# Gathers of a mixture-of-experts combine tied to expert steps, and a rearranged final LayerNorm

### Which function is being tuned?

```python
x = _layernorm(x + attn_blocks(x))
x = _layernorm(x + cross_attention(x, ctx, mask))
# third block, a decoder layer
xn = _rmsnorm(x, gamma1)
attn_out = causal_attention(xn) + xn
an = _rmsnorm(attn_out, gamma2)
shared = gelu(an @ sh_w1 + sh_b1) @ sh_w2 + sh_b2
aff = softmax(an @ router_w + router_b)            # 31 experts
topv, topi = top_k(aff, 3)
gates = sum(one_hot(topi) * topv)
h = gelu(einsum('bsd,edh->besh', an, re_w1) + re_b1)
routed = einsum('bse,besh,ehd->bsd', gates, h, re_w2) + gates @ re_b2
out = _layernorm(x + shared + routed + an + attn_out)
```

### What was edited?

- Every gather now waits on `m_a`, the count of finished steps. The gates of the 36 gathers are spread over 30 steps, six gathers for five steps. The first 24 gathers need the stores of only the first 14 slot batches and read only that part of `slot_out`, and the last 12 wait for all 17. The first gather also waits until the hidden matmuls of the last slot batch are done.
- The pieces of GpSimd's inverse root for groups 0 and 1 run after all gathers. The roots of groups 2 and 3 are made by ScalarE (Sqrt) and VectorE (reciprocal and a multiply).
- The last `combine` is moved one step earlier. The last dense step writes its four output tiles to four PSUM banks, and is added tile by tile, with the statistics of each tile between the adds.

```diff
-                         DENSE_K + 26: 6, DENSE_K + 28: 7, DENSE_K + 30: 8}
+                         DENSE_K + 26: 6, DENSE_K + 28: 7, DENSE_K + 29: 8}
...
+        EARLY_BATCHES = -(-(3 * SA + E) // 4)
+        GATHER_FROM = SLOT_K + EARLY_BATCHES + 1
...
+        LAST_BANK = (bank[2 + (len(STEPS) - 1) % 2], bank[4], bank[5], bank[6])
+        LAST_ORDER = (("add", 0), ("rstd", 2), ("negmean", 2), ("add", 1), ("add", 2), ("add", 3), ("rstd", 3), ("negmean", 3))
+        LAST_DONE = {what: i + 1 for i, what in enumerate(LAST_ORDER)}
...
             def gather(g, j):
                 for i in range(g * TPG, (g + 1) * TPG):
-                    pool.indirect_dma_start(out=yg[:, j, i, :], out_offset=None, in_=slot_out,
+                    pool.wait_ge(m_a, GATHER_FROM + (12 * g + 4 * j + i % TPG) * 5 // 6)
+                    pool.indirect_dma_start(out=yg[:, j, i, :], out_offset=None, in_=slot_out[0:EARLY_BATCHES * TPG * 128, :] if g < 2 else slot_out,
...
-            for r in range(3):
-                pool.wait_ge(t_s[r], 16 * len(range(r, NBATCH, 3)))
...
+            for r in range(3):
+                pool.wait_ge(t_s[r], 16 * len(range(r, EARLY_BATCHES, 3)))
+            pool.wait_ge(m_h, SLOT_K + NBATCH)
             for g in range(2):
                 for j in range(3):
                     gather(g, j)
-            last_root(0, 0)
+            for r in range(3):
+                pool.wait_ge(t_s[r], 16 * len(range(r, NBATCH, 3)))
             for j in range(3):
                 gather(2, j)
-            for i, g in enumerate(NORMS[1:]):
-                last_root(i + 1, g)
+            for i in range(2):
+                last_root(i, NORMS[i])
...
+                if i < 2:
+                    act.wait_ge(s_rs, NG + 2 * i + 2)
+                else:
+                    act.wait_ge(l_a, LAST_DONE["negmean", i])
...
+            def last_deviation(i, g):
+                act.wait_ge(s_mv, NG + i + 1)
+                act.activation(sdev[:, i - 2, :], mv[:, g, :, 1], ACT.Sqrt, bias=eps_o[:, 0:1]).then_inc(s_ss, 1)
+
+            act.activation(sdev[:, 2, :], eps_o[:, 0:TPG], ACT.Sqrt)
             for i, g in enumerate(NORMS):
+                if i >= 2:
+                    last_deviation(i, g)
                 last_apply(i, g, range(TPG) if i < 3 else range(2, TPG))
...
+            def last_rstd(i, g):
+                dve.wait_ge(s_ss, NG + i - 1)
+                nc.vector.reciprocal(rstd[:, g, :], sdev[:, i - 2, :]).then_inc(l_a, 1)
+                dve.wait_ge(l_a, LAST_DONE["rstd", i])
+                nc.vector.scalar_tensor_tensor(mneg[:, g, :], mv[:, g, :, 0], -1.0, rstd[:, g, :], ALU.mult, ALU.mult)\
+                    .then_inc(l_a, 1)
+
+            def last_add(q):
+                k = len(STEPS) - 1
+                n = (NG - 1) * TPG + q
+                dve.wait_ge(m_a, k)
+                dve.wait_ge(m_y, k + q + 1)
+                nc.vector.scalar_tensor_tensor(res[:, n, :], LAST_BANK[q][:, 0:D], gate[:, n, STEPS[k][1]:STEPS[k][1] + 1],
+                                               res[:, n, :], ALU.mult, ALU.add).then_inc(l_a, 1)
+
+            def last_tile_stats(q):
+                dve.wait_ge(l_a, LAST_DONE["add", q])
+                nc.vector.bn_stats(st[:, NG - 1, q, :], res[:, (NG - 1) * TPG + q, :]).then_inc(s_st, 1)
+
+            for k in range(1, len(STEPS) - 1):
...
-            dve.wait_ge(m_a, len(STEPS))
-            last_stats(3, 3)
-            dve.wait_ge(s_rs, NG + 2 * 3 + 1)
+            last_add(0)
+            last_rstd(2, 2)
+            last_add(1)
+            last_tile_stats(0)
+            last_add(2)
+            last_tile_stats(1)
+            last_add(3)
+            last_tile_stats(2)
+            last_tile_stats(3)
+            last_moments(3, 3)
+            last_rstd(3, 3)
...
-                        last = nc.tensor.matmul(bank[2 + p][:, i * D:(i + 1) * D], h, we2[:, :] if e == E else experts[:, e, 1, :],
-                                                start=True, stop=True)
+                        dst = LAST_BANK[i][:, 0:D] if k == len(STEPS) - 1 else bank[2 + p][:, i * D:(i + 1) * D]
+                        last = nc.tensor.matmul(dst, h, we2[:, :] if e == E else experts[:, e, 1, :], start=True, stop=True)
+                        if k == len(STEPS) - 1 and i < TPG - 1:
+                            last.then_inc(m_y, 1)
```

More of the change, by code:

```diff
@@ L177, in program @@
         ssm = sb("ssm", [128, 2, NT])
+        sdev = ssm[:, 0, 0:3 * TPG].rearrange("p (g t) -> p g t", t=TPG)
         sse = sb("sse", [128, 2, NT])
@@ L341, in program @@
         s_vbb = sem("v_bias_loaded")
-        s_ss = sem("square_sums_done")
+        s_ss = sem("square_sums_then_last_deviations_done")
         s_rms = sem("rms_steps_done")
@@ L380, in program @@
         m_y = sem("expert_output_done")
+        l_a = sem("last_vector_step_done")
         m_a = sem("expert_output_added")
@@ L1317, in last_apply @@
             def last_apply(i, g, tiles):
-                act.wait_ge(s_rs, NG + 2 * i + 2)
+                if i < 2:
+                    act.wait_ge(s_rs, NG + 2 * i + 2)
+                else:
+                    act.wait_ge(l_a, LAST_DONE["negmean", i])
                 for q in tiles:
@@ L1841, in last_stats, with last_moments @@
                     nc.vector.bn_stats(st[:, g, q, :], res[:, g * TPG + q, :]).then_inc(s_st, 1)
+                last_moments(i, g)
+            def last_moments(i, g):
                 dve.wait_ge(s_st, TPG * (NG + i) + TPG)
@@ L1845, in last_stats @@
                 last.then_inc(s_mv, 1)
-            for k in range(1, len(STEPS)):
+            def last_rstd(i, g):
[15 more added lines that the diff above has]
+            for k in range(1, len(STEPS) - 1):
                 if slot_batch(k + 2) is not None:
```

### Where does the old version spend its time?

How to read it: one execution, slowest core, us unless ns; L and a number is a source line. 1 busy time by engine, 2 the same in 40 slices (tenths; PEclk the granted TensorE clock), 3 DMA queues, 4 the chain that set the end, 5 groups by cost and what they waited for, 6 DMA issues and landing times.

```text
span 903.2 us, 17391 instructions
## 1 busy us (share of the span) xinstructions
PE 803.7 (89%) x5325; PEld 531.4 (59%) x5325; DVE 689.0 (76%) x2494; ACT 572.8 (63%) x1445; POOL 561.5 (62%) x638
## 2 busy tenths in 40 slices
PE   5899999998789999999899999999988889893864
PEld 2344444444567677775466766766665568881643
DVE  4788888888879888899788599689949835651756
ACT  3678877884689999997566475476535653540324
POOL 5888888887641333333777496577969786437151
PEclk9899999999999999999999999999999999997888
DMA  8300000000051111001222122212222444532011
GB/s 235 109 1 0 1 1 0 1 1 0 1 135 54 54 53 43 2 2 48 53 69 68 48 55 65 68 40 59 76 59 59 132 150 132 174 108 53 4 36 47
DMA packets 57851, 51.88 MB, mean 57 GB/s; under 512 B 11586, under 2 KB 43042, under 8 KB 57762
## 3 DMA queue, kind: packets, MB, share of 16 engines
q1 hardware_dynamic: 55394, 46.05, 18.4%
q0 software_dynamic: 2304, 4.72, 1.8%
q10 hardware_dynamic: 64, 0.02, 0.0%
HBM read 21.66 MB, written 12.32 MB: 38 GB/s over the span
## 4 chain that ended last, share of the span: by engine, by line
PE 50%; POOL 19%; DVE 13%; issue 8%; ACT 5%; another core or an unknown queue 4%; ACTq 0%; DVEq 0%; POOLq 0%
PE psum L2028 5%; PE psum L2199 4%; DVE area L1482 4%; PE psum L2061 4%; POOL area L970 4%; PE psum L2045 3%; PE psum L2336 3%; PE psum L2355 3%; PE psum L2394 3%; PE psum L2087 3%; POOL area L879 3%; PE psum L2258 3%; PE psum L2372 2%; POOL slot_in L958 2%
## 5 line engine op out<-in xcount | busy, mean ns | idle before, releaser
L970 POOL TENSOR_TENSOR area<-area,rinv 128x512 f32<-128x512 f32 x64 | 94.2, 1472 | 69.2 <-DVE rinv L1803 68.8
L1275 ACT ACTIVATE area<-area,negmax 128x128 f32<-128x128 f32 (+1 forms) x256 | 112.8, 444 | 17.9 <-DVE negmax L1482 17.0
L1122 ACT ACTIVATE area<-area,negmax 128x256 f32<-128x256 f32 x256 | 108.8, 505 | 0.3
L1482 DVE CUSTOM_DVE_ANT_0 area<-psum,area 128x256 f32<-128x256 f32 x256 | 93.2, 420 | 17.6 <-PE psum L2013 16.8
L1470 DVE SCALAR_TENSOR_TENSOR area<-psum,ccol,cs 128x512 f32<-128x512 f32 x128 | 89.4, 740 | 21.1 <-PE psum L2061 20.9
L1482 DVE CUSTOM_DVE_ANT_0 area<-psum,maskc 128x128 f32<-128x128 f32 (+1 forms) x256 | 75.8, 351 | 9.8 <-issue 5.5
L2028 PE MATMUL psum<-ident,area 128*128 128x128 f32 x512 | 70.9, 279 | 9.1 <-DVE area L1522 7.6
L2061 PE MATMUL psum<-area,qkw 128*128 128x512 f32 x128 | 71.7, 642 | 7.7 <-DVE area L1470 5.0
L1777 DVE SCALAR_TENSOR_TENSOR ntok<-psum,gate,ntok 128x128 f32<-128x128 f32 x140 | 39.4, 343 | 44.8 <-remote 30.5
L2028 PEld LDWEIGHTS psum<-ident,area 128*128 128x128 f32 x512 | 56.9, 142 | 18.5 <-issue 11.1
L1265 ACT ACTIVATE area<-psum 128x512 f32<-128x512 f32 x32 | 19.1, 597 | 75.6 <-PE psum L2394 67.5
(11 more groups left out here) (308 smaller groups left out, 2120.5 us busy)
## 6 DMA issues: line engine op xcount, KB each, us to landing
area<-area SPq DMA_DIRECT2D x256, 64.0 KB
slot_out<-area SPq DMA_DIRECT2D x17, 256.0 KB, 2.3
area<-slot_in SPq DMA_DIRECT2D x8, 512.0 KB, 4.1
slot_in<-gate SPq DMA_DIRECT2D x5, 768.0 KB, 4.6
area<-in_L_ffn_re_w SPq DMA_DIRECT2D x14, 256.0 KB
area<-in_mask_BxSxS_ik SPq DMA_DIRECT2D x8, 256.0 KB, 3.6
area<-in_L_attn_W SPq DMA_DIRECT2D x5, 256.0 KB, 6.1
area<-in_x SPq DMA_DIRECT2D x4, 256.0 KB, 3.5
```

The costliest lines, as they stand in the source:

```text
L970: pool.tensor_tensor(p4, p4, rinv[:, u % 4, 0:4].unsqueeze(2).to_broadcast([128, 4, w]), ALU.mult)\
L1122: last = act.activation(P[:, n % 4, r, mm, :], P[:, n % 4, r, mm, :], ACT.Exp, bias=negmax[:, n % 4, r, mm:mm + 1], scale=-1.0)
L1275: last = act.activation(Pc[:, u % 4, r, mm, 0:w], Pc[:, u % 4, r, mm, 0:w], ACT.Exp, bias=negmax[:, u % 4, r, mm:mm + 1], scale=-1.0, accu ...
L1482: return nc.vector.tensor_tensor_reduce(out=dst, in0=scores, in1=mask, scale=1.0, scalar=HIGHEST, op0=ALU.add, op1=ALU.min, accum_out=low)
```

### How fast was the old version?

| | kernel before |
|---|---|
| time, median of 3 | 904.88 us |
| profiled execution, time | 905.01 us |
| its span | 903.2 us |
| TensorE busy | 803.7 us (89%) |
| VectorE busy | 689.0 us (76%) |
| ScalarE busy | 572.8 us (63%) |
| GpSimd busy | 561.5 us (62%) |
| mean granted TensorE clock | 0.967 of full |
| TensorE busy, 820 to 840 us | 5.25 of 20 us, granted clock 0.59 |
| TensorE busy, 840 to 860 us | 20.00 of 20 us, granted clock 0.92 |
| TensorE busy, 860 to 880 us | 12.65 of 20 us, granted clock 0.84 |

### What did the forecast say?

The prediction took TensorE to set the dense steps' pace, 1.75 us each, except in two stretches beside the gathers. From 904.9 us it took 23 for the stretches and 0.5 for the end: about 881.5 us, range 871 to 896.

### What happened to the run time?

The edit saved 3.2% of the run time.

The kernel after takes 876.0 us (median of 4 runs, 875.06 to 876.24). Beside it, the kernel before took 904.76 us (4 runs, 903.38 to 906.44). The ratio is 0.968, with a 95% interval of 0.967 to 0.970, so the change makes the kernel 28.8 us faster. The forecast was 881.5 us, with a range of 871 to 896.

A forecast was written before the change was run, and what follows sets the result against it.

The forecast's parts named there:

- two stretches beside the bursts: Dense steps, 813.88 to 842.36 and 862.04 to 881.44 us, beside GpSimd's bursts of 24 and 12 gathers: 32 us lost.
- 9 of 32 us: Dense steps: a few waits of 2 to 3 us replace the long ones, some 9 us left, a gain of 23.
- engines out of instructions: Dense steps: VectorE and ScalarE wait, once 11.21 us, because their instruction fetches come late behind the gathers.
- one gather every 1.46 us: Dense steps: gates put six gathers in five steps of 1.75 us, hardly sparser than one every 1.25.
- starved steps also stop the gathers: Dense steps: when an engine starves, steps and gathers stop, so the late fetch can land; part of the 23 us gain.
- 0.5 us to the roots on ScalarE and VectorE: At the end, a Sqrt and a reciprocal replace GpSimd's root, whose power is 1.01 us: 0.5 us gained.
- The forecast's rival: Gather traffic delays each fetch: stalls over all 30 steps, late gathers hold up the last combines, 912 us; chance slower 0.08.

The follow-up runs named there:

- the runs with multiplies: The kernel after, three or six one-column GpSimd multiplies ahead of each gather in place of its wait on a step: 874.3 us with three, 888.8 us with six.

### Why was the prediction right in its time, and where its reasons were wrong?

**Main cause.** The kernel became 28.8 us faster. A dense step is one expert on 512 tokens: a hidden matmul, a gelu on ScalarE, output matmuls and an add on VectorE. From the first to the last of the 32 gelus the kernel gained 28.4 us, because GpSimd no longer issues long runs of gathers back to back; the end gained another 2.6, and 2.1 us were lost ahead of the dense steps, in code that is the same. While GpSimd issues one gather every 1.25 us, ScalarE and VectorE learn later and later that TensorE has finished. These are two rows of the timeline before, a hidden matmul and the gelu that needs it, and then the chain ahead of that gelu:

```profile
815.61 1.02 PE L2336 MATMUL psum<-area 128*128 128x512 f32 x2
...
837.79 0.69 ACT L1253 ACTIVATE area<-psum,b1T 128x512 f32<-128x512 f32 x1 [16.15 <-remote]
```
```profile
832.90 4.88 another core or an unknown queue
837.77 0.02 issue
837.79 0.70 ACT area L1253
```

The matmul ended at 816.6 in the trace, and its semaphore was raised at 837.77, 21 us later. With the waits of the gathers on finished steps taken out again, and the rest of the change kept, the kernel took 908.0 us and its dense steps 93.7 us. With these waits replaced by a fixed pause on GpSimd that mostly sets one gather every 1.62 us, it took 874.3 us and the dense steps 54.3 us, which is their undisturbed time. Why TensorE's semaphores are raised late stays open.

**The size of what was to be had: right.** The forecast counted 32 us lost in two stretches beside the bursts. From first to last gelu the kernel before took 87.8 us and undisturbed steps take 54.3, so 33.5 were lost.

**What would be left: mis-sized.** The forecast left 9 of 32 us. The profile after has 5.1 us left (59.4 against 54.3). The waits are of 2 to 3 us, as forecast, but they are five hitches that cost 0.6 to 2.0 us each. So the dense steps gained 28.4 us where 23 were forecast; the 2.1 us that came in ahead of the dense steps hid part of that.

**Why the engines waited: wrong.** The forecast read the waits as engines out of instructions, whose fetches came late behind gather traffic. Three things contradict it. With the waits on steps taken out, VectorE and ScalarE resumed three times in 30 us in which no instruction packet moved; the kernel before has none from 821 to 837.7 us either, and VectorE resumed at 833.0. Nor did anything hold the engines once their semaphore was raised: the gelu at 841.3 us of that kernel started 0.02 us after it, and the add at 835.8 us 0.09 us after it. The semaphore itself is late. And with the waits out and an eighth of the bytes per gather nothing got better (909.5 us). The waits are for TensorE's completions. The forecast came close to the time although this reason was wrong, and that was partly luck: it needed only that sparser or interrupted gathers shorten the waits.

**Why the gates help: half right.** The forecast said that the gates, the waits of the gathers on finished steps, set one gather every 1.46 us, hardly sparser than 1.25, and that they work because starved steps also stop the gathers. The stop is there: GpSimd stands 2.0 to 2.8 us at each of the first four hitches, and the lateness can't build up. But a stop is not needed. A fixed pace of 1.62 us, 1.70 on average, loses nothing in the steps. The gates came to 1.60 us on average, in runs of about six gathers at 1.25 us and a stop, and each run brings its own small hitch. Whether an even pace of 1.46 us would do is not shown. With the gates added alone to the kernel before, where GpSimd starts behind them and issues eleven in a row, a gelu waited 6.4 us and the kernel took 881.5 us, 6.9 us more in the dense steps than with the whole change. The earlier first gather, which the forecast gave nothing, is one of the parts that share these 6.9 us.

**The end: mis-sized.** The forecast gave 0.5 us to the roots on ScalarE and VectorE, against the 1.01 us of GpSimd's power. Measured are 2.6 us, both with the whole change and with the waits on steps taken out of it, while these waits alone kept the old 14.8 us after the last gelu. The reason is a row that it didn't look at: GpSimd closes with a DRAIN of 6.2 us, which begins when GpSimd has nothing more to do. Before, that was at 896.8, so the program ended at 903.2, 2.9 us after the last store was seen. What the forecast did count, a shorter way through the roots, came to nothing: from the last gelu to the issue of the last store it is 9.5 us before and after. The forecast left out that the Sqrt makes ScalarE load a table for 1.28 us right behind the last gelu, which stands in the chain after.

**The forecast's rival.** It held that stalls would be spread over all 30 steps whatever the pacing. The fixed pause of one gather every 1.62 us refutes it: all 31 steps took 1.75 or 1.76 us.

### What carries over to other kernels?

Indirect DMAs of GpSimd that run beside a tight TensorE pipeline should be spaced, not only started in time: here 1.62 us from one to the next cost the matmuls nothing, and 1.25 us in long runs cost over 30 us. The spacing has its own price: at 2.04 us the last of the 36 gathers came too late for the combines, and the kernel took 888.8 us. A wait that a profile gives to nobody ("remote", on one core) is best read by asking which signal the engine needed and when its producer's row ended, before a cause is named. And GpSimd should get its last instruction more than 6 us before the program's end, as its closing DRAIN took 6.2 us here.

### What was not expected of the hardware?

- **Late completions.** The lateness grows within a run of gathers. With the waits on steps taken out, the steps kept their 1.75 us while six gathers were issued, and then the gelus came 4.5, 9.1 and 21.7 us apart. It is gone 2 to 6 us after the last gather of a run (by 874.1 and 839.3 us in the kernel before, whose gathers end at 871.9 and 835.2; by 850.5 with the waits out, where they end at 844.7). That looks like a queue served a little more slowly than every 1.25 us, somewhere between GpSimd's gathers and the raising of TensorE's semaphores. This is argued and not shown. The limit lies between 1.26 and 1.62 us here. In the runs with multiplies the gap in which GpSimd issues nothing also grew from 0.30 to 0.64 us, and pace and gap were not separated.
- **Clock on top.** With the waits taken out, TensorE stood for 7.1 us before 820.4. The granted clock was 0.50, that is the level of 1.2 GHz, from 820 to 840 us, and the hidden matmuls at 822.3 took 1.91 us instead of 1.02.
- **GpSimd's closing DRAIN** was 6.21 us in every kernel. On VectorE and ScalarE it was 0.64 to 0.91 us, and on TensorE 1.15, or 2.06 with six multiplies ahead of each gather. The Trainium skill, VectorE: DVE Perf Modes, "The DRAIN you can't avoid", tells of DRAINs of the preamble and postamble, which the runtime adds around a kernel, at a constant of about 12 ns on all engines. The rows here stand on a line of the kernel itself, and only SyncE's, of 7 ns, is near that.
